# Eight shared tiles with a whole second product, and row transposes of the second half by DMA

### What does this kernel compute?

```python
def _L0_ffn_ref(x, Wr, W1s, b1s, W2s, b2s, W1p, b1p, W2p, b2p):
    shared = gelu(x @ W1s + b1s) @ W2s + b2s
    rw = jax.nn.softmax(x @ Wr, axis=-1)
    topw, topi = jax.lax.top_k(rw, K)
    topw = topw / jnp.sum(topw, axis=-1, keepdims=True)
    ...
    routed = jnp.einsum('bsed,bse->bsd', priv, mask)
    return shared + routed
x = x + _L0_gnn_ref(_layernorm(x, axis=-1), adj, ...)
x = x + _L0_ffn_ref(_layernorm(x, axis=-1), ...)
```

### What was edited?

Three things: `WHOLE` goes from 6 to 8; the whole second products of tiles 4 to 7 alternate between two PSUM banks, so that tile 5 need not wait for tile 4's addition; and the rows of tiles 8 to 15 are transposed by SP with DMA from SBUF straight to their place, 4 DMAs a tile, in place of PE's transposes and ACT's copies. PE's and DVE's order of work in the second half is rewritten with them.

```diff
--- before.py
+++ after.py
@@ -42,7 +42,7 @@
 NR = PHASES * TILES
 RING4 = 4
 RING8 = 8
-WHOLE = 6
+WHOLE = 8
 EARLY = 4
 AHEAD = 10
 GROUP = 6
@@ -242,6 +242,7 @@
         bn_ready, scale_in, wr_cut = sem("bn_ready"), sem("scale_in"), sem("wr_cut")
         c_relu, c_mm, c_out = (sem(n) for n in ("c_relu", "c_mm", "c_out"))
         y_done, y_t, x2_done = sem("y_done"), sem("y_t"), sem("x2_done")
+        xt_turned = [sem(f"xt_turned{t}") for t in range(HT, NT)]
         row_done, row_t, xt_out, lg_done = (
             sem(n) for n in ("row_done", "row_t", "xt_out", "lg_done"))
         exp_in, exp_done = sem("exp_in"), sem("exp_done")
@@ -283,6 +284,9 @@
             v = rows_of_tile(t).bitcast(f16)
             return v[:, :, 0:D], v[:, :, D:2 * D]
 
+
+        def down_bank(t):
+            return 4 if t < EARLY else 4 + t % 2
 
         def shared_bank(t, c):
             return 2 + c % 2 if t < EARLY else c
@@ -367,6 +371,14 @@
 
             sp.wait_ge(x2_done, NT + RING)
             sp.dma_start(b2p_raw, b2p.rearrange("(o e) d -> o (e d)", o=1).broadcast_to((2, E * D))).then_inc(b2p_loaded, 16)
+
+
+            both_parts = r2h.rearrange("p (s n) -> p s n", s=2)
+            for t in range(HT, NT):
+                sp.wait_ge(pay_l, t + 1)
+                for j in range(BT):
+                    w = slice(t * T + j * P, t * T + (j + 1) * P)
+                    sp.dma_start_transpose(both_parts[:, :, w], rows_of_tile(t)[:, j, 0:D].bitcast(f16)).then_inc(xt_turned[t - HT], 16)
 
             at = sp.alloc_register("row_at")
 
@@ -675,11 +687,10 @@
             for t in range(HT, NT):
                 n = t - HT
                 pay_high(t)
-                if n:
-                    turned(t - 1)
                 if n in (2, 3, 6, 7):
                     gelus_whole(4 + n // 4, ((0, 1), (2, 3))[n % 2])
-            turned(NT - 1)
+            gelus_whole(6)
+            gelus_whole(7)
             exponentials(1)
             with act.Fori(WHOLE // 2, NT // 2) as i:
                 for u in range(2):
@@ -1078,14 +1089,14 @@
                 tt(h_lo[u][:, c * T:(c + 1) * T], h32[:, c * T:(c + 1) * T], h_hi[u][:, c * T:(c + 1) * T],
                    ALU.subtract).then_inc(lo_done, 1)
 
-            def shared_out(b_, t):
+            def shared_out(t):
                 v.wait_ge(down_done, t + 1 + RING)
-                stt(residual(t), four(bank[b_][:, :]), 1.0 / WSCALE, residual(t), ALU.mult, ALU.add).then_inc(ffn_out, 1)
+                stt(residual(t), four(bank[down_bank(t)][:, :]), 1.0 / WSCALE, residual(t), ALU.mult, ALU.add).then_inc(ffn_out, 1)
 
             def shared_step(u, t):
                 for c in range(FC):
                     shared_low(1 - u, t + 1, c)
-                shared_out(4 + u, t)
+                shared_out(t)
 
             rows_out(0)
             rows_out(1)
@@ -1096,13 +1107,14 @@
                         v.wait_ge(pool_pow, BATCH + 5)
                     rows_out(t + 2)
             x2_steps(HT, AHEAD)
-            shared_out(4, 0)
+            shared_out(0)
             choose(0)
-            shared_out(4, 1)
+            shared_out(1)
             weigh(0)
             place(0)
-            x2_steps(AHEAD, NT)
-            shared_out(4, 2)
+            x2_steps(AHEAD, AHEAD + 3)
+            shared_out(2)
+            x2_steps(AHEAD + 3, NT)
             v.wait_ge(pool_pow, BATCH + 6)
             rows_out(HT)
             rows_out(HT + 1)
@@ -1113,11 +1125,13 @@
                         v.wait_ge(pool_pow, BATCH + 7)
                     rows_out(t + 2)
                 if t - HT in (1, 5):
-                    shared_out(4, 3 + (t - HT) // 4)
+                    shared_out(3 + (t - HT) // 4)
+            shared_out(5)
+            shared_out(6)
             choose(1)
-            shared_out(4, 5)
             weigh(1)
             place(1)
+            shared_out(7)
             for c in range(FC):
                 shared_low(0, WHOLE, c)
             shared_step(0, WHOLE)
@@ -1128,7 +1142,7 @@
             for t in range(WHOLE + 2, NT - 2):
                 shared_step(t % 2, t)
             shared_step(0, NT - 2)
-            shared_out(5, NT - 1)
+            shared_out(NT - 1)
 
 
             def low(g, r, n):
@@ -1289,7 +1303,10 @@
                 ins.then_inc(row_t, 1)
 
             def logits(t):
-                pe.wait_ge(xt_out, t + 1)
+                if t < HT:
+                    pe.wait_ge(xt_out, t + 1)
+                else:
+                    pe.wait_ge(xt_turned[t - HT], 16 * BT)
                 for j in range(BT):
                     w = slice(t * T + j * P, t * T + (j + 1) * P)
                     at = (t % HT * BT + j) * E
@@ -1318,9 +1335,9 @@
             def whole_down(t, blocks=range(BT)):
                 if 0 in blocks:
                     pe.wait_ge(gelu_done, FC * (t + 2))
-                    pe.wait_ge(ffn_out, t + RING)
+                    pe.wait_ge(ffn_out, t + RING if t <= EARLY else t + 1)
                 for j in blocks:
-                    o = bank[4][:, j * D:(j + 1) * D]
+                    o = bank[down_bank(t)][:, j * D:(j + 1) * D]
                     mm(o, ones16[:, :], b2s_full, start=True, stop=False)
                     for c in range(FC):
                         ins = mm(o, h_all[t % 2][:, c * T + j * P:c * T + (j + 1) * P], w2s[:, c * D:(c + 1) * D],
@@ -1356,8 +1373,8 @@
             turn_back(AHEAD)
             turn_back(AHEAD + 1)
             whole_down(1)
+            shared_up(2)
             ranks(0)
-            shared_up(2)
             turn_back(AHEAD + 2)
             whole_down(2)
             turn_back(AHEAD + 3)
@@ -1367,26 +1384,25 @@
             turn_back(AHEAD + 5)
             whole_down(3)
             pe.wait_ge(ranks_out, 1)
-            for t in range(HT, NT):
-                rows_t(t)
-                if t > HT:
-                    logits(t - 1)
-                n = t - HT
-                both = (2 * (n % 2), 2 * (n % 2) + 1)
-                if n in (0, 1, 4, 5):
-                    if n == 0:
-                        pe.wait_ge(x2_done, NT + RING)
-                    shared_up(4 + n // 4, both)
-                if n in (3, 4):
-                    whole_down(4, (2 * n - 6, 2 * n - 5))
-                if n == 7:
-                    whole_down(5, (0, 1))
-            logits(NT - 1)
-            whole_down(5, (2, 3))
+            pe.wait_ge(x2_done, NT + RING)
+            shared_up(4)
+            whole_down(4)
+            for t in range(HT, HT + 3):
+                logits(t)
+            shared_up(5)
+            whole_down(5)
+            logits(HT + 3)
+            logits(HT + 4)
+            shared_up(6)
+            logits(HT + 5)
+            whole_down(6)
+            logits(HT + 6)
+            logits(HT + 7)
+            shared_up(7)
+            whole_down(7)
+            ranks(1)
             shared_up(WHOLE)
-            ranks(1)
             shared_up(WHOLE + 1)
-            pe.wait_ge(ffn_out, WHOLE + RING)
             parted_down(0, WHOLE)
             with pe.Fori(WHOLE // 2, NT // 2 - 1) as i:
                 for u in range(2):
```

### What does the profiler show before the change?

One profiled execution on the slowest core, in us unless ns is written; L12 is line 12 of the kernel. 1 busy time (PEld: TensorE's weight loads), 2 busy tenths in 40 slices (PEclk: granted clock), 3 DMA queues, 4 the chain that ended last, 5 costly groups with the idle time before them and its releaser, 6 DMA issues.

```text
span 654.7 us, 16865 instructions
## 1 busy us (share of the span) xinstructions
PE 536.6 (82%) x4899; PEld 388.4 (59%) x4899; DVE 434.9 (66%) x1057; ACT 348.5 (53%) x664; POOL 313.9 (48%) x284
## 2 busy tenths in 40 slices
PE   5939999997795596777879738999999399999991
PEld 3514344443333375565557627888888288898990
DVE  2977997544468969857866417677777077687780
ACT  4711132222674583374669526666676077676760
POOL 4435699100000302841356724677666436676774
PEclk9959999999797599898879959999999699999996
DMA  7940144803400000210193238999995156656630
GB/s 257 315 152 19 47 146 142 243 17 128 176 0 1 1 2 25 75 56 28 50 305 103 105 86 205 228 198 187 223 228 154 44 128 134 139 126 127 141 90 0
DMA packets 100339, 79.10 MB, mean 121 GB/s; under 512 B 49258, under 2 KB 90659, under 8 KB 100275
## 3 DMA queue, kind: packets, MB, share of 16 engines
q1 hardware_dynamic: 90962, 56.99, 34.3%
q0 software_dynamic: 9312, 21.26, 11.4%
HBM read 34.04 MB, written 36.72 MB: 108 GB/s over the span
## 4 chain that ended last, share of the span: by engine, by line
PE 52%; DVE 17%; issue 9%; DMA 6%; POOL 5%; ACT 5%; SPq 2%; ACTq 1%; POOLq 0%; DVEq 0%
PE bank L1191 13%; PE bank L1190 13%; PE bank L1192 12%; PE bank L1264 4%; PE bank L1234 3%; PE bank L1326 3%; DMA region<-first_rows 2%; POOL result L538 2%; POOL first_rows L521 2%; DVE st L777 1%; DVE region L758 1%; DMA second_rows<-store 1%; DVE st L915 1%; ACT region L698 1%; DVE store L820 1%
## 5 line engine op out<-in xcount | busy, mean ns | idle before, releaser
L1190 PE MATMUL bank<-region 128*128 (+3 forms) x1288 | 306.5, 261 | 45.7 <-DMA region<-first_rows 15.6
L1191 PE MATMUL bank<-region 128*128 (+3 forms) x1288 | 310.3, 262 | 0.1
L1192 PE MATMUL bank<-region 128*128 (+3 forms) x1288 | 309.4, 261 | 0.0
L698 ACT ACTIVATE region<-bank,vec 128x256 f32<-128x256 f32 x312 | 130.0, 471 | 102.7 <-PE bank L1192 72.8
L1190 PEld LDWEIGHTS bank<-region 128*128 128x128 f16 (+1 forms) x1288 | 127.9, 99 | 80.8 <-issue 53.3
L1136 DVE TENSOR_TENSOR region<-region 128x512 f16<-128x512 f32 x156 | 108.1, 693 | 86.4 <-ACT region L707 74.4
L1191 PEld LDWEIGHTS bank<-region 128*128 128x128 f16 (+1 forms) x1288 | 127.9, 99 | 29.8 <-issue 7.0
L1192 PEld LDWEIGHTS bank<-region 128*128 128x128 f16 (+1 forms) x1288 | 128.3, 100 | 28.7 <-issue 2.4
L529 POOL DMA_INDIRECT second_rows<-store x78 | 81.3, 1043 | 52.9 <-DVE store L1158 33.6
L538 POOL DMA_INDIRECT result<-store x78 | 81.5, 1046 | 49.2 <-DVE store L1158 26.7
L521 POOL DMA_INDIRECT first_rows<-store,idx x48 | 48.3, 1007 | 50.1 <-DVE store L1083 37.6
(11 more groups left out here) (183 smaller groups left out, 701.8 us busy)
## 6 DMA issues: line engine op xcount, KB each, us to landing
store<-first_rows SPq DMA_DIRECT2D x39, 260.0 KB
store<-second_rows SPq DMA_DIRECT2D x39, 132.0 KB
weights_cut<-wprep SPq DMA_DIRECT2D x9, 512.0 KB, 3.1
region<-weights_cut SPq DMA_DIRECT2D x1, 4608.0 KB, 14.4
region<-in_adj SPq DMA_DIRECT2D x8, 512.0 KB, 7.6
store<-in_x SPq DMA_DIRECT2D x8, 512.0 KB, 7.8
first_rows<-trash SPq DMA_DIRECT2D x15, 260.0 KB
second_rows<-trash SPq DMA_DIRECT2D x15, 260.0 KB
```

Of the source, the lines that this page charges most:

```text
L698: nc.scalar.activation(h32[:, 2 * T * u + c * TR:2 * T * u + (c + 1) * TR], bank[2 * u + c // 2][:, c % 2 * TR:(c % 2 + 1) * TR], ACT.Gelu ...
L1190: mm(o, lh, rh, start=start, stop=False)
L1191: mm(o, lh, rl, start=False, stop=False)
L1192: return mm(o, ll, rh, start=False, stop=stop)
```

### What were the times without the change?

| what | value |
|---|---|
| median of 3 runs | 656.41 us (655.95 to 656.71) |
| profiled execution, its own time | 656.68 us |
| profiled execution, span | 654.7 us |
| PE busy | 536.6 us, 82% |
| DVE busy | 434.9 us, 66% |
| ACT busy | 348.5 us, 53% |
| POOL busy | 313.9 us, 48% |
| mean granted PE clock | 0.92 |

### Did it help?

Change in run time: +1.3%.

The changed kernel took 664.75 us (663.8 to 665.7) against 656.23 us for the kernel before: a ratio of 1.0129, with a 95% interval of 1.0112 to 1.0147. It is slower by about 8.5 us. The forecast was 652 us, with 645 to 660.

A forecast was written before the change was run, and what follows sets the result against it. The second half was taken to wait in turn for its logits, VectorE's routing and parted tiles with TensorE full. 11 us less behind the routing and 6.5 us more ahead gave 4.5 us faster: 652 us, 645 to 660.

The forecast's parts named there:

- The step that failed: SyncE's DMA transposes: 128 rows estimated at half of 1.32 us for 256 rows, 2.6 us a tile, 21 us for eight.
- the strongest way to slower: SyncE's 128-row transposes cost as much as 256-row ones: 42 us, choice 18 us later, 663 us; slower in all 0.24.
- The gain of two tiles: Behind the routing: tiles 6 and 7 become whole, done before or during it, 11 us less.
- two turns of 5.5 us: Parted tiles behind the routing repeat every 5.5 us with TensorE full; two such repeats leave that stretch.
- The cost of the new order: Ahead of the routing: TensorE's 25 us of work plus 4 us of waits from about 275.7 us; choice 6.5 us later.
- waits for gelus: TensorE behind each first product ahead of the choice: 0.72 us each, some 1 to 2 us a tile, 4 us in all.

### Why was the prediction wrong?

**The main cause: the count of DMA transposes times a fixed price of issue.** Each of the 32 transposes of 128 rows held SyncE for 1.25 us, 42.0 us in all with the gaps, from 272 to 314 us. The logits of the second half need them, and the second choice of experts, with the placing and dispatch of rows behind it, needs the logits. The choice started at 316.3 us in place of 298.5 us. With the transposes left out it started at 301.3 us and the kernel took 648.3 us; with them, 664.8 us. Half as many, at full size, put it at 308.7 us and 656.7 us; as many at half the size left it at 315.2 us and 665.0 us. So 15.0 of the 17.8 us of delay are the transposes', and they go by number and hardly by size.

**The step that failed.** I took one transpose of 256 rows at 1.32 us and put half of that, about 0.65 us, for 128 rows: 2.6 us a tile and 21 us for the second half, said to keep up with VectorE's cutting of rows. The price does not scale: 1.22 us (median) for 256 rows from DRAM, 1.25 us for 128 rows from SBUF, 1.23 us for 128 rows of half the width. A tile took 5.2 us of the queue, while VectorE finished the cuts of the first seven tiles 2.2 us apart on average (272.1 to 285.4 us), faster even than the 2.6 us of the estimate. I had no row that showed two sizes, and assumed proportion. The case in which the price is the same was named as the strongest way to slower, with the choice 18 us later and 663 us in all; the choice came 17.8 us later and the time was 664.75 us. The mechanism was understood and given too small a chance (0.24 for slower by any way): one price seen at one size does not say whether it belongs to the size or to the instruction, and neither guess deserved more than half.

The Trainium skill, in "DMA: Bandwidth & Descriptors", section "Rules for kernel authors", advises merging small transfers: "under 64 KB you're paying mostly overhead". This case's traces agree for the issue of transposes, and up to 128 KB: 32, 64 and 128 KB took 1.23, 1.25 and 1.22 us of the issuing queue.

**The gain of two tiles was right.** I expected 11 us less behind the choice, two turns of 5.5 us. The stretch from the start of the choice to the first routed transpose fell from 85.46 to 75.82 us, 9.6 us. It has two parts. From the first table of tile rows on VectorE to the first routed transpose it fell from 63.6 to 52.3 us, 11.3 us, which fits the two turns. From the choice to that table it rose from 21.9 to 23.5 us; tile 7's whole product now stands there, and no run shows whether it is the cause. The first table is the first of these lines in the chain before, the second in the chain after:

```profile
320.40 0.50 DVE wprep L1059
```

```profile
339.84 0.49 DVE wprep L1070
```

In the four other kernels with eight whole tiles the stretch from the choice to the first routed transpose was 75.2 to 76.6 us, wherever the choice began; and from there to the end of the span every kernel took 268 to 271 us. This is why, within some 3 us, the start of the choice decides the time.

**The cost of the new order was overestimated, by its starting point.** I expected the choice 6.5 us later: 25 us of TensorE's work (three fp32 products, three first products, eight logits) and 4 us of waits for gelus, counted from 275.7 us. Without the transposes the choice came 2.7 us later. Tile 3's second product, where the count starts, ended at about 271.3 us there, in place of 275.6 us. The additions and products ahead of it were also moved by the change; which of these moves did it, no run shows. From there to the choice it took 30.0 us against the 29 us of the sum. TensorE was busy for 24.6 us of it and waited 5.4 us for gelus, 3.8 us of them in front of tile 4's second product, which then took 5.6 us in place of 4.5 us at a granted clock of 0.70. With TensorE turning the rows again, the choice came 13.2 us later and the kernel took 656.6 us, no gain over the kernel before.

**The waits also met an in-order engine.** With half the transposes, all issued by 293.6 us, 7.5 us were still lost: the logits stood ahead of shared products in TensorE's program, which waited 4.9 us for them, and tile 5's first product behind the wait ran slowly, 4.3 us in place of 2.6 us. In the windows view, 280 to 290 us, TensorE was busy for 4.91 us at a granted clock of 0.67 with the transposes, and for 8.84 us at 0.90 without them (columns: window, length, busy us and instructions of PE, PEld, DVE, ACT, POOL, granted clock, DMA share, GB/s). First the kernel with 32 transposes:

```profile
280.00:290.00 10.00, 4.91 (x54) 4.59 (x53) 5.36 (x15) 1.26 (x2) 7.29 (x7) 0.67 0.49 134
```

and the same window with none:

```profile
280.00:290.00 10.00, 8.84 (x88) 7.07 (x87) 5.79 (x15) 4.21 (x7) 7.17 (x7) 0.90 0.23 81
```

The DMA engines are busy for half of their time in the first, so the transfers do not fill them. With transposes of half the size their share in this window is 0.36, and the issues come at the same pace. So it is the number of issues that is scarce; what SyncE does or waits for in the 1.25 us of one, the traces do not show. After its waits TensorE ran first products of 128x512 at 0.43 us apart for a time in place of 0.22 us (from 290.5 and from 317.5 us). The first of these did not delay the choice: TensorE waited for transposes twice more behind it (2.84 us up to 305.79 us, 3.62 us up to 315.81 us).

### What carries over to other kernels?

Price a DMA transpose by the number of issues on its queue, here 1.22 to 1.25 us each between 32 and 128 KB, and compare that sum with the time in which the results are wanted; moving work off busy engines is no gain when a serial queue with a longer sum takes it over. Where one measured duration must be carried to another size, give the fixed and the proportional reading separate sums and let the range hold both. And where an in-order engine must wait for such a queue, put what does not need it in front of the wait.

### What did the runs show of the hardware that was not expected?

A transpose's issue did not depend on the amount turned: it was 1.25 us for 128 x 256 and 1.23 us for 128 x 128 fp16 values from SBUF, and 1.22 us for 256 x 256 from DRAM, where the source differs too. By contrast, a plain load of 260 KB on the same queue took 0.37 to 0.42 us. In the chain of waits of the kernel after (start us, us, what), the reading of a row number and then such a load:

```profile
398.28 0.28 SPq L386
398.75 0.42 SPq L403
```

Whether a second issuing queue would help was not tried. The Trainium skill, in "DMA: Bandwidth & Descriptors", section "Rules for kernel authors", warns that two streams that both transpose can silently corrupt both destinations when in flight together; no run here shows it.
